# The front stage of a graph network kernel: attention vectors as the fixed operand, projection steps spread later, last diagonal stores awaited in the next stage

### Which function is being tuned?

```
h = (x @ W).reshape(N, heads, out_ch)          # 512 -> 8 heads x 128
a_src = jnp.einsum('nhc,hc->nh', h, att_src)   # 8 logits for each node
a_dst = jnp.einsum('nhc,hc->nh', h, att_dst)
e = jax.nn.leaky_relu(a_src[src] + a_dst[dst], NEG_SLOPE)
...
out = jax.ops.segment_sum(h[src] * alpha[:, :, None], dst, num_segments=N)
```

### What was edited?

Four things are changed in the front stage. (1) The product for the logit weights is turned round: the attention vectors are placed into zeroed blocks (att_blocks, one of 128 x 40 for each head) and held fixed, and w_turned (128 x 512 for each head) streams through, 8 products that add up in one bank of PSUM; ScalarE saves the 40 x 512 rows, and after count 0 four transposes turn them. (2) The projection starts at step 15 instead of 7, and a tile has 5 steps, of which 4 hold a quarter; the list of steps is 67 long instead of 50. (3) The closing work on the last two tiles (take_logs, add_loops, finish_rows, the total of edges) gets places in steps 51 to 56 between the remaining projections. (4) The last two diagonal blocks go to columns of x_sb that are no longer read, and the wait for their stores moves into the GAT stage, ahead of the head FREE_HEADS.

```diff
-    START = 7
-    PARTS = 4
+    START = 15
+    PARTS = 5
     STEPS = max(G, START + PARTS * T + 2)
+    ROWS = G + 1
+    LOGS = G + 3
+    ENDS = G + 6
...
+        def plain_diag(t):
+            if t < T - 2:
+                return early_diag[:, t % 2]
+            return x_sb[0:P, 0, (t - T + 2) * P:(t - T + 3) * P]
...
-                sp.dma_start(log_rows[own, own], plain_diag[:, t % 2]).then_inc(diag_stored[t % 2], 16)
+                sp.dma_start(log_rows[own, own], plain_diag(t)).then_inc(diag_stored[t % 2] if t < T - 2 else gat.diag_stored, 16)
...
-                sp.wait_ge(diag_stored[i], 16 * T // 2)
+                sp.wait_ge(diag_stored[i], 16 * (T - 2) // 2)
...
+            def place_atts():
+                dve.wait_ge(att_zeroed, 1)
+                dve.wait_ge(att_loaded, 32)
+                step = DST + H + 1
+                for i in range(2):
+                    placed = dve.tensor_copy(att_blocks[:, i * DST:i * DST + (H - 1) * step + 1:step], att[:, i])
+                placed.then_inc(att_placed, 1)
...
-            dve.wait_ge(group_saved, G)
-            dve.tensor_reduce(row_total[:], group_total[:], AX_X, ALU.add).then_inc(total_step, 1)
-            finish_rows(T - 2)
-            add_loops(T - 1)
-            finish_rows(T - 1)
-            dve.tensor_scalar(k.minus_targets[:], k.end_cols[:, 1], -1.0, None, ALU.mult)
+                if s == ROWS:
+                    finish_rows(T - 2)
+                    dve.wait_ge(group_saved, G)
+                    dve.tensor_reduce(row_total[:], group_total[:], AX_X, ALU.add).then_inc(total_step, 1)
+                    dve.tensor_scalar(k.minus_targets[:], k.end_cols[:, 1], -1.0, None, ALU.mult)
+                if s == LOGS:
+                    add_loops(T - 1)
+                if s == ENDS:
+                    finish_rows(T - 1)
...
-            take_logs(T - 1)
+                if s == LOGS:
+                    take_logs(T - 1)
...
-                for c in range(K):
-                    for head in range(H):
-                        made = pe.matmul(wa_bank[:, c, :, head], w_turned_sb[:, head, c * 128:(c + 1) * 128], att[:, :, head],
-                                         start=True, stop=True)
-                made.then_inc(wa_summed, 1)
+                for head in range(H):
+                    made = pe.matmul(wa_rows_bank, att_blocks[:, head * (DST + H):(head + 1) * (DST + H)], w_turned_sb[:, head],
+                                     start=head == 0, stop=head == H - 1)
+                made.then_inc(wa_summed, 1)
+
+            def turn_wa():
+                pe.wait_ge(ident_made, 1)
+                pe.wait_ge(wa_rows_saved, 1)
                 for c in range(K):
-                    for head in range(H):
+                    block_t = pe.transpose(wa_bank[:, c], wa_turned[:, c * 128:(c + 1) * 128], k.ident[0:DST + H, 0:DST + H])
+                block_t.then_inc(wa_turned_done, 1)
...
                 t, n = part_of(s)
-                if n is not None and t < T:
+                if n is not None and t < T and n < 4:
                     project(t, n)
-            pe.wait_ge(total_step, 1)
...
+                if s == ENDS:
+                    total()
...
                 if head == FREE_HEADS:
                     sp.wait_ge(summed, FREE_HEADS * T)
+                    sp.wait_ge(gat.diag_stored, 32)
```

More of the change, by code:

```diff
@@ L192, in stage_front @@
         loop_counts, loop_logs, loop_fence = (sb(what, [P, P]) for what in ("loop_counts", "loop_logs", "loop_fence"))
-        plain_diag = sb("plain_diag", [P, 2, P])
+        early_diag = sb("plain_diag", [P, 2, P])
         group_total, row_total, least = sb("group_total", [P, G]), sb("row_total", [P, 1]), sb("least", [P, 1])
@@ L197, in stage_front @@
         wa = sb("wa", [128, K, DST + H])
+        att_blocks = sb("att_blocks", [CH, H * (DST + H)])
+        wa_turned = counts[0:DST + H, 1].rearrange("p g w -> p (g w)")[:, 0:K * 128]
         ends_loaded, ends_cast, zeroed, padded, ident_made, based, part_step, key_done = (
@@ L208, in stage_front @@
         w_loaded = [k.sem(f"w_loaded{c}_fr") for c in range(K)]
-        w_turned_loaded, att_loaded, w_high_done, w_low_done, wa_zeroed, wa_summed, wa_saved, x_high_done, \
+        w_turned_loaded, att_loaded, att_zeroed, att_placed, w_high_done, w_low_done, wa_summed, wa_rows_saved, wa_turned_done, \
+            wa_saved, x_high_done, \
             x_low_done, h_summed, h_saved, logits_summed, logits_saved, dst_turned, dst_saved = (
-                k.sem(f"{what}_fr") for what in ("w_turned_loaded", "att_loaded", "w_high_done", "w_low_done", "wa_zeroed",
-                                                 "wa_summed", "wa_saved", "x_high_done", "x_low_done", "h_summed", "h_saved",
+                k.sem(f"{what}_fr") for what in ("w_turned_loaded", "att_loaded", "att_zeroed", "att_placed", "w_high_done",
+                                                 "w_low_done", "wa_summed", "wa_rows_saved", "wa_turned_done", "wa_saved", "x_high_done", "x_low_done", "h_summed", "h_saved",
                                                  "logits_summed", "logits_saved", "dst_turned", "dst_saved"))
@@ L226, in stage_front @@
         SMALL = 3 * BANK
-        wa_bank = k.psum[:, SMALL:SMALL + K * 2 * H].rearrange("p (c i h) -> p c i h", c=K, i=2)
+        wa_rows_bank = k.psum[0:DST + H, 7 * BANK:7 * BANK + K * 128]
+        wa_bank = k.psum[:, 6 * BANK:6 * BANK + K * (DST + H)].rearrange("p (c i) -> p c i", c=K)
         dst_bank = k.psum[0:P, SMALL + 128:SMALL + 128 + T * H]
@@ L288, in _ @@
             pool.memset(k.ident[:], 0.0).then_inc(zeroed, 1)
+            pool.memset(att_blocks[:], 0.0).then_inc(att_zeroed, 1)
             pool.iota(group_base[:], [[k.P, k.groups]], base=0, channel_multiplier=0,
@@ L297, in _ @@
             pool.memset(k.ones_row[:], 1.0).then_inc(ident_made, 1)
-            pool.memset(wa[:], 0.0).then_inc(wa_zeroed, 1)
         @block.vector
@@ L367, in finish_rows @@
                 dve.wait_ge(fences_ready, 2 * t + 2)
-                if t >= 2:
+                if t >= T - 2:
+                    dve.wait_ge(x_low_done, 2)
+                elif t >= 2:
                     dve.wait_ge(diag_stored[t % 2], 16 * (t // 2))
-                dve.tensor_tensor(plain_diag[:, t % 2], k.log_counts[:, t, own], fence[:, own], ALU.min
+                dve.tensor_tensor(plain_diag(t), k.log_counts[:, t, own], fence[:, own], ALU.min
                                   ).then_inc(diag_taken, 1)
@@ L390, in _ @@
                         group_keys(s)
+                    if s == 0:
+                        place_atts()
                     hots(s)
@@ L434, in save_h, with save_wa_rows @@
                 saved.then_inc(h_saved, 1)
+            def save_wa_rows():
+                act.wait_ge(wa_summed, 1)
+                act.copy(wa_turned, wa_rows_bank).then_inc(wa_rows_saved, 1)
             def save_wa():
[L437 to L441, removed]
+                act.wait_ge(wa_turned_done, 1)
+                act.copy(wa[:], wa_bank).then_inc(wa_saved, 1)
             def save_logits(j):
@@ L478, in cut_w @@
                 act.copy(w_high[:, c], w_rows[:, c]).then_inc(w_high_done, 1)
-            save_wa()
+            save_wa_rows()
             for s in range(STEPS):
@@ L483, in _ @@
                     save_group(s)
+                if s == 0:
+                    save_wa()
                 if CUT <= s < CUT + K:
@@ L514, in weigh_atts @@
                 pe.wait_ge(w_turned_loaded, 16)
-                pe.wait_ge(att_loaded, 32)
+                pe.wait_ge(att_placed, 1)
+                for head in range(H):
[5 more added lines that the diff above has]
+                pe.wait_ge(wa_rows_saved, 1)
                 for c in range(K):
-                    for head in range(H):
-                        made = pe.matmul(wa_bank[:, c, :, head], w_turned_sb[:, head, c * 128:(c + 1) * 128], att[:, :, head],
-                                         start=True, stop=True)
-                made.then_inc(wa_summed, 1)
+                    block_t = pe.transpose(wa_bank[:, c], wa_turned[:, c * 128:(c + 1) * 128], k.ident[0:DST + H, 0:DST + H])
+                block_t.then_inc(wa_turned_done, 1)
             def logits(j):
@@ L555, in project, with total @@
                     product.then_inc(h_summed, 1)
+            def total():
+                pe.wait_ge(total_step, 1)
+                pe.wait_ge(ident_made, 2)
+                pe.wait_ge(dst_saved, 1)
+                pe.matmul(total_bank, row_total[:], k.ones[0:P, 0:1], start=True, stop=True).then_inc(total_step, 1)
             weigh_atts()
@@ L560, in _ @@
                     count(s)
+                if s == 0:
+                    turn_wa()
                 if LOGITS <= s < LOGITS + len(spans):
@@ L565, in _ @@
                 t, n = part_of(s)
-                if n is not None and t < T:
+                if n is not None and t < T and n < 4:
```

(11 more changed lines are left out.)

### Where does the old version spend its time?

One profiled execution on the slowest core, in us unless ns is written; L12 is line 12 of the kernel. 1 busy time (PEld: TensorE's weight loads), 2 busy tenths in 40 slices (PEclk: granted clock), 3 DMA queues, 4 the chain that ended last, 5 costly groups with the idle time before them and its releaser, 6 DMA issues. The chain is left out here.

```text
span 1868.6 us, 34942 instructions
## 1 busy us (share of the span) xinstructions
PE 1648.2 (88%) x14126; PEld 1532.3 (82%) x14126; DVE 1316.0 (70%) x2322; ACT 1171.1 (63%) x2108; POOL 54.8 (3%) x63
## 2 busy tenths in 40 slices
PE   7996599999979999973979999997698899999861
PEld 5885599999859999973978888887697788888861
DVE  4986699999468999964327777775642677777566
ACT  2444488888647888874437788872343678887232
POOL 0000000000000000000001000001100100000020
PEclk9998699999988999995988999998899899999985
DMA  4112122300002110003665333002167633310203
GB/s 163 48 49 66 52 98 84 118 28 2 1 18 94 39 44 28 28 1 123 155 181 124 94 86 77 25 2 56 33 157 198 139 93 73 80 38 2 56 2 115
DMA packets 71405, 134.06 MB, mean 72 GB/s; under 512 B 13829, under 2 KB 42333, under 8 KB 69956
## 3 DMA queue, kind: packets, MB, share of 16 engines
q1 hardware_dynamic: 71236, 131.73, 24.8%
HBM read 88.34 MB, written 32.01 MB: 64 GB/s over the span
## 5 line engine op out<-in xcount | busy, mean ns | idle before, releaser
L938 PE MATMUL banks<-h,probs_t_gat 125*125 125x128 f32 (+1 forms) x3200 | 377.4, 274 | 0.0
L938 PEld LDWEIGHTS banks<-h,probs_t_gat 125*125 125x125 f32 x3200 | 368.2, 191 | 0.0
L1768 DVE CUSTOM_DVE_ANT_0 probs_att<-banks,logs_or_y 125x1250 f32<-125x1250 f32 x160 | 233.5, 1459 | 148.5 <-PE banks L1672 147.0
L1728 ACT COPY probs_t_att<-banks 125x375 f32<-125x375 f32 (+1 forms) x480 | 206.2, 533 | 77.5 <-PE banks L1682 77.2
L924 PE MATMUL banks<-ident,probs_gat 125*125 125x125 f32 x1600 | 214.6, 283 | 41.2 <-ACT probs_gat L1012 41.2
L1720 ACT ACTIVATE probs_att<-probs_att,neg_max_att 125x1250 f32<-125x1250 f32 x160 | 218.2, 1364 | 50.4 <-DVE neg_max_att L1768 50.4
L1125 DVE CUSTOM_DVE_ANT_0 probs_gat<-probs_gat,log_counts 125x1250 f32<-125x1250 f32 x160 | 232.0, 1450 | 0.1
L924 PEld LDWEIGHTS banks<-ident,probs_gat 125*125 125x125 f32 x1600 | 195.4, 196 | 44.0 <-ACT probs_gat L1012 44.0
L1012 ACT ACTIVATE probs_gat<-probs_gat,neg_max_gat 125x1250 f32<-125x1250 f32 x160 | 212.6, 1329 | 15.3 <-DVE neg_max_gat L1125 14.9
L1682 PE MATMUL banks<-ident,probs_att 125*125 125x125 f32 x1600 | 194.2, 278 | 0.0
L1021 ACT COPY probs_t_gat<-banks 125x1250 f32<-125x1250 f32 x160 | 190.1, 1188 | 2.6 <-PE banks L924 2.6
(11 more groups left out here) (205 smaller groups left out, 2602.9 us busy)
## 6 DMA issues: line engine op xcount, KB each, us to landing
a_pair<-a_src_rows SPq DMA_DIRECT2D x30, 610.4 KB
logs_or_y<-log_rows SPq DMA_DIRECT2D x20, 610.4 KB
q_first<-q_rows SPq DMA_DIRECT2D x12, 1000.0 KB, 17.1
q_rows<-q_out_qkv SPq DMA_DIRECT2D x40, 250.0 KB, 4.4
q_att<-q_rows SPq DMA_DIRECT2D x8, 1000.0 KB, 18.0
log_counts<-counts_fr SPq DMA_DIRECT2D x50, 122.1 KB
k_halves<-k_low_qkv SPq DMA_DIRECT2D x20, 250.0 KB, 5.7
x_cols<-feature_cols SPq DMA_DIRECT2D x2, 2500.0 KB
```

Of the source, the lines that this page charges most:

```text
L938: total = pe.matmul(out_bank(u), probs_t[:, u % KEPT, i], rows, start=i == 0, stop=i == T - 1)
L1728: act.copy(probs_t[:, u % TURNED, lo:hi].rearrange("p c n -> p (c n)"), turned(u, j)).then_inc(piece_saved, 1)
L1768: dve.tensor_tensor_reduce(probs[:, u % SLOTS], scores, logs[:, t % KEPT], -1.0, -FLOOR, ALU.add, ALU.min, neg_max[:, column(u)]).then_inc ...
```

### How fast was the old version?

| what | before |
|---|---|
| time, median of 3 | 1861.59 us |
| the profiled execution's own time | 1870.33 us |
| its span | 1868.6 us |
| TensorE matmul busy over the span | 1648.2 us (88%) |
| VectorE busy over the span | 1316.0 us (70%) |
| ScalarE busy over the span | 1171.1 us (63%) |
| last count of the front stage ends | about 171 us |
| first instruction of VectorE in the GAT stage | 202.01 us |

### What happened to the run time?

The kernel now needs 1.5% less time.

| | before | after |
|---|---|---|
| time, median of 4 each, same chip | 1862.85 us | 1834.56 us |
| ratio, with 95% interval | | 0.985 (0.9827 to 0.9872) |
| span of the profiled execution | 1868.6 us | 1833.6 us |
| last count of the front stage ends (TensorE) | 171.1 us | 154.4 us |
| a_pair loads issued (the first of four) | 175.42 us | 156.40 us |

A forecast was written before the change was run, and what follows sets the result against it. It took the front stage as bound by TensorE while counting, then by a tail with TensorE idle. Start about 5 us, counting about 12 and the tail's earlier GAT start summed to about 26 us: 1836 us, range 1829 to 1849.

The forecast's parts named there:

- The start: Logit weights, front stage: 64 two-column products (13.8 us) become 16 passes (about 7.3 us), plus save and transposes; gain about 5 us.
- The counting: Front stage: twelve projection quarters (17.6 us) move behind it; VectorE binds steps 7 to 14, so about 12 us come off.
- The tail: Front stage's end: late quarters fill it, diagonal stores no longer awaited; GAT stage starts 3 to 5 us after TensorE ends.
- Nothing behind it changes: After the front stage: no change; the wait moved into the GAT stage comes long after the stores landed.
- The way to the other side: Front stage: no start gain, VectorE-bound counting, late projections queue; ends 6 us later, 1868 us; slower by over 0.3%: 0.02.

### Why was the prediction right?

The forecast was 1836 us (1829 to 1849) from a gain of 26 us; measured were 1834.56 us and 28.3 us. The cause is the front stage, which ends 27.18 us sooner (GAT stage at 174.83 instead of 202.01 us). It has three parts. By what each is worth when it alone is put back: the projection's steps 10.1 us (with them as before the GAT stage starts at 184.93 instead of 174.83 us), the wait for the last diagonal stores 8.2 us, the two-column products for the logit weights 6.55 us. The largest by this measure is work taken out of the counting, which TensorE bounds, and put into a tail in which it stood still. The order depends on the other parts: the wait moved alone, in the kernel before, brings 12.2 us. The three don't have to add up to 27.18, as each tail hides a part of the others. What adds up is the chain: the a_pair loads (the first two heads' source logits, issued when the last count is saved) are issued 19.02 us sooner (156.40 instead of 175.42), the stage no longer waits until the stores behind them have landed (26.59 us after that issue) but at best until the queue has issued them (14.03 us), which is 12.56 us, and 4.40 us are given back since the projection left over ends later than that. 19.02 + 12.56 - 4.40 = 27.18.

Point by point:

- **The start: about 5 us.** It said that 16 passes of 512 columns replace 64 two-column ones. With the two-column products put back alone the GAT stage starts 6.55 us later, so the step was right and its size a little low. The passes took 9.74 us, more than the 7.3 us summed and more than the 1 us allowed for slow first products, but the counts behind them no longer run slowly: the first two take 1.62 us each, where they took 5.64 us together before. That second gain, 2.4 us, the sum had left out.
- **The counting: about 12 us of the 17.6 us of twelve quarters.** The last count ends 16.65 us sooner, 6.4 us of it from the start, so 10.3 us are the counting's. VectorE sets the pace where there is no projection, as said (17.26 us for 8 steps, VectorE busy for 16.58 of them), at 2.16 us a step, not 2.4. This term is mis-sized: 8 of the 12 quarters, 11.8 us, are taken out of that stretch and it shrinks by 5.2 us; the other 4, 5.9 us, come out of the rest of the counting, which shrinks by 5.5. Nor did the 12 us follow from the 2.4 us a step: eight such steps take 19.2 us instead of 22.47, a gain of 3.3, and with 5.9 for the other four quarters that is 9.2 us. The forecast that the last count ends near 154 us (154.4 measured) came so close partly by luck, as the start was 1.4 us too low and the counting 1.7 us too high.
- **The tail: TensorE ends near 172 us, the GAT stage starts at 176 us.** Measured: the last product begins at 171.1 us, its save ends at 172.6, and the stage starts at 174.83. The other limit there, the queue that issues the diagonal stores, was not in the sum. It would have let the stage start at 170.43 us (14.03 us after the a_pair issue), so here it cost nothing; with fewer quarters left over it sets the end.
- **Nothing behind it changes.** From the start of the GAT stage to its second layer it is 284.4 us before and 284.2 us after.
- **The way to the other side** (slow wide products, counting bound by VectorE, late projections waiting behind the last logarithm; 1868 us) had a true part in each of the first two, but the third did not come: the last logarithm ran from 161.24 us on beside the projection of tile 8, and the gap that TensorE had behind it was under 0.5 us.

What the prediction did not see is that the late start is worth nothing at the end, within a microsecond. With the projection's first step back at 7 and only the free step in every five kept, the GAT stage starts at 174.77 us, and the kernel took 1837.68 us beside 1865.62 for the kernel before it (0.9841, 0.9811 to 0.987; the change has 0.985). That execution was 0.9 us ahead of the changed kernel's at its first count, so a difference of that size can't be told from its trace, and the ratios don't tell the two kernels apart either. The late start brings the a_pair issue from 160.74 to 156.40 us, 4.34 us, but twelve quarters behind the counting instead of five end the stage 4.40 us after the queue would have been ready. With the late start and no free step the stage starts at 180.19 us.

The Trainium skill, Perfetto Trace Analysis, section Optimization Strategy, says of kernels whose most contended engine changes over time that interleaving such regimes may help beside work inside each. The trace agrees: the 12 quarters came out of stretches where TensorE had been busy for all of 115.05 us (22.47 and 92.58) and went to one where it had been busy for 0.21 of 30.95 us.

How far the times bear this out: with one exception, the interval of each kernel's ratio holds what the start of its GAT stage gives (17.1 us for the steps put back, for instance, is 0.991, and 0.9911 was measured). The exception is the kernel with the wait put back, whose trace says 0.991 where 0.9845 to 0.99 was measured; the profiled execution was the slowest of its four (1851.05 us, median 1843.88), and without the 2.6 us that it had lost before the end of the counting it would say 0.990. In one profiled execution the stretch from the second layer to the end differs by up to 12 us between kernels that do the same there (see the last section), so for the parts the traces of the front stage decide.

### What carries over to other kernels?

A tail is worth reading backwards as a race: find every contender for its end (here the landing of the stores, their issue by the queue, and the leftover projection), give each a time from one anchor (here the a_pair issue), and the gain of a change is the difference of the maxima, not the sum of what was saved. Move work out of the stretch that its engine bounds only until the stretch is bound by the next engine, and only as much as the tail holds: with one step in five kept free of projection, five quarters left for the tail did as well as twelve. A queue that issues DMAs is such a contender by itself, even when nobody waits for the data, and what it issues may in turn wait for another engine.

### What did the runs show of the hardware?

- **Issuing one small store can hold the queue for over 4 us.** Right behind four a_pair loads of 610 KB the queue needed 8.64 to 8.69 us for two stores of 61 KB, in every kernel (8.68 us from 178.31 us on in the kernel before). 4.1 us of it is the wait until VectorE has made the second block. The second store by itself, which began only after its block was written, took 4.3 to 4.4 us to issue (4.41 in the kernel before), and one such store earlier in the same stage 0.49 us (at 170.99 us). Why it takes so long there wasn't isolated.
- **The clock in light steps.** Where TensorE had paused between counts, the granted clock fell to 0.50, its level of 1.2 GHz, and was back at 0.91 within 4 us; the kernel before does not show this at that place (1.00 from 48 to 54 us). Not every such pause did it: the changed kernel did 0.04 us of work from 58 to 60 us and kept 1.00 until 68 us. In the changed kernel TensorE did 0.01 us of work between 46 and 48 us, then:

```profile
46.00:48.00 2.00, 0.01 (x1) 0.04 (x1) 2.00 (x3) 0.11 (x2) 0.00 (x0) 1.00 0.29 49
48.00:50.00 2.00, 2.00 (x14) 1.81 (x15) 2.00 (x4) 0.00 (x0) 0.00 (x0) 0.73 0.14 45
50.00:52.00 2.00, 2.00 (x12) 2.00 (x12) 2.00 (x3) 0.47 (x2) 0.00 (x0) 0.50 0.00 1
52.00:54.00 2.00, 2.00 (x18) 2.00 (x18) 2.00 (x4) 1.31 (x3) 0.00 (x0) 0.91 0.20 62
```

  VectorE, which sets the pace there, was busy for every one of these microseconds, so it can have cost little. A second such stretch, in the execution with the wait put back (0.56 and 0.50 from 60 to 66 us), came with a loss of about 2 us between the saves of counts 11 and 13.
- **The clock column doesn't show every slow stretch.** In the kernel before it says 1.00 from 26.7 to 32.3 us, where the first 26 count products run. Minimum, median and maximum length (ns) of their weight loads and products:

```profile
L509 PEld LDWEIGHTS banks<-offset_hot,key_hot_fr x26: 225/230/230, 26.7 to 31.8; 125*125 125x125 bf16 x26
L509 PE MATMUL banks<-offset_hot,key_hot_fr x26: 402/415/447, 26.7 to 32.0; 125*125 125x250 bf16 x26
```

  The same instructions have these medians, 230 and 415 ns, in the changed kernel where the column says 0.50 (50 to 52 us), and 137 and 270 ns where it says 1.00 from 67 to 155 us. So the first 26 ran at the lower level although the column says the higher one. The wide passes look alike: the column says 1.00 from 13 to 24 us, but they are spaced 0.86 us apart at first and 0.43 us later, as their weight loads in the changed kernel show:

```profile
13.64 0.19 PEld L548 LDWEIGHTS banks<-w_turned,att_blocks_fr 128*40 128x40 f32 x1 [0.66 <-issue]
14.50 0.19 PEld L548 LDWEIGHTS banks<-w_turned,att_blocks_fr 128*40 128x40 f32 x1 [0.66 <-issue]
...
19.35 0.12 PEld L548 LDWEIGHTS banks<-w_turned,att_blocks_fr 128*40 128x40 f32 x1 [0.31 <-issue]
19.78 0.12 PEld L548 LDWEIGHTS banks<-w_turned,att_blocks_fr 128*40 128x40 f32 x1 [0.31 <-issue]
```

  The Trainium skill, TensorE: Matmul & The Clock Gate, section Wait — 56ns, not 53.3ns?, puts back-to-back products at N / 1.2 GHz while the array is cold and at N / 2.4 GHz and some 2.5 ns once warm. For 512 columns that is 0.43 and 0.22 us by the page; the f32 passes here take twice as long at either spacing, so only the factor of two between the two spacings can be compared, and it agrees.
- **The rest of the kernel varies by itself.** From the first product of h with the second layer's attention vectors to the last VectorE instruction that makes z_fin from PSUM, near the kernel's end, the profiled executions took 1367 us before, 1360 us after, and 1356 to 1368 us in four of the variants, whose instructions there are the same. The kernel before with only the wait moved had the shortest (1355.7 us) and the one with the steps put back the longest (1368.0 us). So of the 35 us between the two spans some 7 us are not the change's.
